# Mixture-of-experts layer: all eight experts on all rows, or the two chosen experts on gathered rows

### What is the reference?

```python
shared_act = jax.nn.silu(jnp.einsum('bsh,hd->bsd', x, shared_gate))
shared_up_out = jnp.einsum('bsh,hd->bsd', x, shared_up)
shared_out = jnp.einsum('bsd,dh->bsh', shared_act * shared_up_out, shared_down)
router_probs = jax.nn.softmax(jnp.einsum('bsh,he->bse', x, router), axis=-1)
topk_probs, topk_idx = jax.lax.top_k(router_probs, TOP_K)          # TOP_K = 2 of 8
coef = jnp.sum(jax.nn.one_hot(topk_idx, E, dtype=x.dtype) * topk_probs[..., None], axis=2)
...
gate = jnp.einsum('th,ehd->etd', x_flat, experts_gate)             # 256 to 128
up = jnp.einsum('th,ehd->etd', x_flat, experts_up)                 # 256 to 128
expert_out = jnp.einsum('etd,edh->eth', jax.nn.silu(gate) * up, experts_down)
routed = jnp.einsum('eth,te->th', expert_out, coef)
return routed.reshape(b, s, h) + shared_out
```

### Which lines change?

L1f is rewritten as three loops, one after the other, and a table in DRAM of 34,560 rows of 1 KB is added, which is written with zeros during the feed-forward part of the first layer.

1. For each batch: normalise, transpose, route, rank the logits; compute the two shared items; count by two kinds of triangular and full matrices of ones how many rows before each row chose the same expert, which gives each row two slots in the table; scatter the normalised rows there with four indirect transfers of 128 rows each. GpSimd issues them.
2. The counts give a list of 39 tiles of 256 rows, each with its expert and its place in the table. For each tile: load 256 rows, transpose and split them, gate and up with the weights of that expert (their place comes from a register), transpose the hidden values, down, evict, and store in the place of the input rows.
3. For each batch: four indirect transfers of 128 rows gather the results, and VectorE adds them to x, times the coefficients.

The coefficients' exponentials are now made by ScalarE for all batches at once, the low parts of the shared hidden values by VectorE, and the normalised rows by ScalarE.

```diff
+        self.SLOTS, self.CLEARS = 135 * 2 * P, 6
+        self.slots = nc.dram_tensor("slots", (self.SLOTS, D), F32, kind="Internal").ap()
+        self.slots_clear = self.sem("slots_clear")
...
+    ROWS = 2 * P
+    PER_E = B * S // ROWS
+    TILES = 2 * B * S // ROWS + E - 1
+    R = 3
+    LOG_BANK, PRE_BANK, GU_BANK, Y_BANK = 1, 2, 3, 5
+    TURNED_BANK, OUT_BANK = 1, 5
+    CH = 2 * TB
...
+        rows_in = c.w_ffn[:, 0:R * 2 * D].rearrange("p (r t d) -> p r t d", r=R, t=2)
+        rows_out = c.w_ffn[:, R * 2 * D:2 * R * 2 * D].rearrange("p (r t d) -> p r t d", r=R, t=2)
+        picked = c.w_ffn[:, 2 * R * 2 * D:2 * R * 2 * D + R * CH * D].rearrange("p (r i d) -> p r i d", r=R, i=CH)
...
+        def since(eng, s, n):
+            if n > 0:
+                eng.wait_ge(s, n)
+
+        def rows_of(row):
+            return c.slots[bass.ds(row, ROWS), :].rearrange("(t p) d -> p t d", p=P)
...
         @block.sync
         def _(sp):
             prefetch(sp)
+            for i in range(R):
+                sp.wait_ge(scattered[i], 16 * CH * len(range(i, B, R)))
+            sp.wait_ge(tabled, TABLE)
+            sp.wait_ge(w_split, len(PIECES))
+
+            row = {}
+
+            def load(n):
+                row[n] = sp.value_load(row_at[0:1, n:n + 1], min_val=0, max_val=c.SLOTS - ROWS)
+                since(sp, row_turned, n - R + 1)
+                sp.dma_start(rows_in[:, n % R, :, :], rows_of(row[n])).then_inc(rows_loaded[n % R], 16)
+
+            def store(n):
+                sp.wait_ge(out_done, n + 1)
+                sp.dma_start(rows_of(row[n]), rows_out[:, n % R, :, :]).then_inc(rows_stored[n % R], 16)
+
+            for n in range(TILES + R):
+                if n < TILES:
+                    load(n)
+                if n >= R:
+                    store(n - R)
...
-            step(-1, 1)
-            pe.wait_ge(w_split, PIECES)
-            batches(pe, step, 0)
...
+            for b in range(B):
+                gate_up(b, 0)
+                if b + 1 < B:
+                    turn(b + 1)
+                gate_up(b, 1)
+                prefix(b)
+                if b + 1 < B:
+                    route(b + 1)
+                down(b, 0)
+                down(b, 1)
+
+            pe.wait_ge(tabled, TABLE)
+            pe.wait_ge(w_split, len(PIECES))
+            expert = {}
+
+            def turn_rows(n):
+                pe.wait_ge(rows_loaded[n % R], 16 * (n // R + 1))
+                if n < 2:
+                    pe.wait_ge(xt_lo_done, B)
+                since(pe, row_lo_done, n - 1)
+                for k in range(KC):
+                    for t in range(2):
+                        last = pe.transpose(c.ps[:, n % 2 * 7, k * S + t * P:k * S + (t + 1) * P],
+                                            rows_in[:, n % R, t, k * P:(k + 1) * P], c.ident[:, :])
+                last.then_inc(row_turned, 1)
+
+            def expert_gate_up(n):
+                e = expert[n] = pe.value_load(expert_at[0:1, n:n + 1], min_val=0, max_val=E - 1)
+                pe.wait_ge(row_lo_done, n + 1)
+                pe.wait_ge(hid_done, 2 * B)
+                since(pe, e_hid_done, n - 1)
+                for t in range(2):
+                    rows = slice(t * P, (t + 1) * P)
+                    for k in range(KC):
+                        last = split3(pe, c.ps[:, GU_BANK + n % 2, t * G2:(t + 1) * G2],
+                                      [x[:, n % 2, k, rows] for x in xt],
+                                      [w[:, k, bass.ds(e * G2, G2)] for w in gu], k == 0, k == KC - 1)
+                last.then_inc(e_banked, 1)
+
+            def turn_hidden(n):
+                pe.wait_ge(e_hid_done, n + 1)
+                if n < 2:
+                    pe.wait_ge(placed_done, PLACE * B)
+                since(pe, ht_lo_done, n - 1)
+                for t in range(2):
+                    last = pe.transpose(c.ps[:, TURNED_BANK + n % 2, t * P:(t + 1) * P], hid_e[:, n % 2, t, :], c.ident[:, :])
+                last.then_inc(e_turned, 1)
+
+            def expert_down(n):
+                e = expert[n]
+                pe.wait_ge(ht_lo_done, n + 1)
+                if n < 2:
+                    pe.wait_ge(x_done, B)
+                since(pe, out_done, n - 1)
+                for t in range(2):
+                    rows = slice(t * P, (t + 1) * P)
+                    last = split3(pe, c.ps[:, OUT_BANK + n % 2, t * D:(t + 1) * D], [h[:, n % 2, rows] for h in ht],
+                                  [w[:, bass.ds(e * D, D)] for w in dn], True, True)
+                last.then_inc(out_banked, 1)
+
+            turn_rows(0)
+            turn_rows(1)
+            for n in range(TILES):
+                expert_gate_up(n)
+                if n + 2 < TILES:
+                    turn_rows(n + 2)
+                if n >= 1:
+                    expert_down(n - 1)
+                turn_hidden(n)
+            expert_down(TILES - 1)
...
+            for b in range(B):
+                rank(b)
+                if b >= 1:
+                    add_y(b - 1)
+                hidden(b, 0)
+                if b + 1 < B:
+                    xt_low(b + 1)
+                hidden(b, 1)
+                places(b)
+                low(b, 0)
+                low(b, 1)
+                if b < EXTRA:
+                    split(len(SHARED) + b, len(SHARED) + b + 1)
+                if b + 2 < B:
+                    stats(b + 2)
+
+            v.wait_ge(placed_done, PLACE * B)
...
+            row_low(0)
+            row_low(1)
+            for n in range(TILES):
+                expert_hidden(n)
+                if n + 2 < TILES:
+                    row_low(n + 2)
+                turned_low(n)
+
+            v.wait_ge(x_done, B)
+            v.wait_ge(powed_done, 1)
+            v.tensor_reduce(denom[:, :], powed[:, :, 0:E], X_AXIS, ALU.add).then_inc(coefs_done, 1)
+            v.wait_ge(coefs_done, 1)
+            v.reciprocal(inv[:, :], denom[:, :]).then_inc(coefs_done, 1)
+            v.wait_ge(coefs_done, 2)
+            v.tensor_tensor(coef[:, :, :], powed[:, :, E:], inv[:, :].unsqueeze(2).broadcast_to([P, NT, 2]), ALU.mult).then_inc(coefs_done, 1)
+            v.wait_ge(coefs_done, 3)
+            for b in range(B):
+                v.wait_ge(picked_in[b % R], 16 * CH * (b // R + 1))
+                for k in range(2):
+                    for t in range(TB):
+                        if k == 1:
+                            v.wait_ge(combined, CH * b + t + 1)
+                        row = c.x[:, b * TB + t, :]
+                        v.scalar_tensor_tensor(row, picked[:, b % R, 2 * t + k, :], coef[:, b * TB + t, k:k + 1], row,
+                                               ALU.mult, ALU.add).then_inc(combined, 1)
...
+            def keep_rows(n):
+                a.wait_ge(out_banked, n + 1)
+                if n >= R:
+                    a.wait_ge(rows_stored[n % R], 16 * (n // R))
+                a.activation(rows_out[:, n % R, :, :], c.ps[:, OUT_BANK + n % 2, :].rearrange("p (t d) -> p t d", t=2),
+                             ACT.Copy).then_inc(out_done, 1)
+
+            a.wait_ge(w_split, len(PIECES))
+            row_high(0)
+            row_high(1)
+            for n in range(TILES):
+                expert_silu(n)
+                if n + 2 < TILES:
+                    row_high(n + 2)
+                if n >= 1:
+                    keep_rows(n - 1)
+                turned_high(n)
+            keep_rows(TILES - 1)
+            a.wait_ge(ranked, RANK * B)
+            a.activation(powed[:, :, :], below[:, :, :], ACT.Exp).then_inc(powed_done, 1)
...
+            def rstds(b):
+                p = b % 2
+                g.wait_ge(stats_done, STATS * (b + 1))
+                since(g, xn_done, TB * (b - 1))
+                g.tensor_tensor(rstd[:, p, :], ve[:, p, :], c.neg_half[:, :], ALU.pow).then_inc(rstd_done, 1)
+                g.wait_ge(rstd_done, b + 1)
+                g.tensor_tensor(shift[:, p, :], mv[:, p, :, 0], rstd[:, p, :], ALU.mult).then_inc(shift_done, 1)
+                g.wait_ge(shift_done, 2 * b + 1)
+                g.tensor_tensor(shift[:, p, :], shift[:, p, :], c.minus_one[:, :], ALU.mult).then_inc(shift_done, 1)
+
+            def scatter(b):
+                g.wait_ge(placed_done, PLACE * (b + 1))
+                for t in range(TB):
+                    for k in range(2):
+                        at = bass.IndirectOffsetOnAxis(slots[:, b, 2 * t + k:2 * t + k + 1], 0)
+                        g.indirect_dma_start(c.slots[:, :], at, xn[:, b % R, t, :], None).then_inc(scattered[b % R], 16)
+
+            def gather(b):
+                since(g, combined, CH * (b - R + 1))
+                for i in range(CH):
+                    at = bass.IndirectOffsetOnAxis(slots[:, b, i:i + 1], 0)
+                    g.indirect_dma_start(picked[:, b % R, i, :], None, c.slots[:, :], at).then_inc(picked_in[b % R], 16)
+
+            rstds(0)
+            rstds(1)
```

(260 more changed lines are left out.)

277 lines of the change are left out of this document (126 added, 151 removed).

### What did one profiled run look like?

One profiled execution on the slowest core, in us unless ns is written; L12 is line 12 of the kernel. 1 busy time (PEld: TensorE's weight loads), 2 busy tenths in 40 slices (PEclk: granted clock), 3 DMA queues, 4 the chain that ended last, 5 costly groups with the idle time before them and its releaser, 6 DMA issues. The chain is left out here.

```text
span 2350.9 us, 45451 instructions
## 1 busy us (share of the span) xinstructions
PE 1924.0 (82%) x13714; PEld 1634.0 (70%) x13714; DVE 1716.2 (73%) x3976; ACT 1128.9 (48%) x2974; POOL 989.1 (42%) x1141
## 2 busy tenths in 40 slices
PE   3998557657888699999988999458889688888997
PEld 2776456645666499999975666358888466658996
DVE  1555899977999755556548888567777599977775
ACT  2332466654666533333325666333333366655554
POOL 0000122223666434444435565367776366642221
PEclk8999698887999899999999999769999899998998
DMA  5000000002000000000010000000000100000002
GB/s 170 1 0 18 1 1 0 0 1 68 1 0 0 18 1 1 0 0 0 0 38 1 0 0 0 19 1 0 0 0 1 36 1 0 0 1 1 0 0 72
DMA packets 27291, 26.60 MB, mean 11 GB/s; under 512 B 2545, under 2 KB 26437, under 8 KB 27205
## 3 DMA queue, kind: packets, MB, share of 16 engines
q1 hardware_dynamic: 27205, 25.54, 3.5%
HBM read 21.34 MB, written 4.19 MB: 11 GB/s over the span
## 5 line engine op out<-in xcount | busy, mean ns | idle before, releaser
L1346 POOL TENSOR_TENSOR L_prob<-L_raw,L_inv 128x512 f32<-128x512 f32 x192 | 204.4, 1064 | 292.2 <-DVE L_inv L1162 292.2
L1735 POOL TENSOR_TENSOR L1f_hid_lo<-L1f_hid,L1f_hid_hi 128x256 fp32r<-128x256 f32 x160 | 117.8, 741 | 221.3 <-ACT L1f_hid_hi L1696 221.3
L84 PE MATMUL ps<-L1f_xt_hi,L1f_w_hi 128*128 128x256 f32 x640 | 185.1, 289 | 0.3 <-DVE L1f_w_lo L1381 0.3
L1260 ACT ACTIVATE L_pt<-ps 128x512 f32<-128x512 f32 x192 | 114.7, 597 | 143.2 <-PE ps L999 139.1
L1690 ACT ACTIVATE L1f_gate<-ps 128x256 f32<-128x256 f32 x160 | 61.5, 384 | 250.8 <-PE ps L84 250.8
L84 PE MATMUL ps<-L1f_xt_hi,L1f_w_lo 128*128 128x256 f32 x640 | 180.9, 283 | 0.0
L84 PE MATMUL ps<-L1f_xt_lo,L1f_w_hi 128*128 128x256 f32 x640 | 180.9, 283 | 0.0
L1145 DVE TENSOR_REDUCE L_neg_max<-ps 128x8 f32<-128x616 f32 x192 | 152.5, 794 | 34.9 <-PE ps L983 33.8
L1614 DVE TENSOR_TENSOR L1f_hid<-L1f_gate,ps 128x256 f32<-128x256 f32 x160 | 67.2, 420 | 140.6 <-ACT L1f_gate L1690 140.6
L84 PE MATMUL ps<-L3f_xt_hi,L3f_w_hi 128*128 128x256 f32 x512 | 149.6, 292 | 5.5 <-DVE L3f_w_lo L1381 5.5
L1967 ACT ACTIVATE L3f_act<-ps,expert_b 128x256 f32<-128x256 f32 x256 | 107.3, 470 | 91.7 <-PE ps L84 90.7
(11 more groups left out here) (344 smaller groups left out, 6784.3 us busy)
## 6 DMA issues: line engine op xcount, KB each, us to landing
x_resid<-in_x SPq DMA_DIRECT2D x1, 4096.0 KB, 17.2
out_x<-x_resid SPq DMA_DIRECT2D x1, 4096.0 KB, 13.5
w_ffn<-in_w_t SPq DMA_DIRECT2D x2, 1024.0 KB, 8.9
w_ffn<-in_expert_w SPq DMA_DIRECT2D x2, 1024.0 KB, 6.5
ctx_t<-in_ctx_t SPq DMA_DIRECT2D x1, 1232.0 KB, 5.7
L0x_hq_tok<-in_ctx SPq DMA_DIRECT2D x1, 1232.0 KB
w_att<-in_W_qv SPq DMA_DIRECT2D x1, 1024.0 KB, 5.6
w_ffn<-in_experts_gate SPq DMA_DIRECT2D x2, 512.0 KB, 4.5
```

The lines of the kernel that those rows point to most:

```text
L84: last = pe.matmul(out, lhs[a], rhs[b], start=start and i == 0, stop=stop and i == 2)
L1260: a.activation(pt[:, m, :, t * P:(t + 1) * P], c.ps[:, PT_BANK + n % 2, :].rearrange("p (i s) -> p i s", i=NP), ACT.Copy).then_inc(pt_done, 1)
L1346: g_.tensor_tensor(prob[:, n, 0:HC * C64].rearrange("p (h s) -> p h s", s=C64), src[:, :, 0:C64], by.broadcast_to([P, HC, C64]), ALU.mult)
L1735: g.tensor_tensor(hid_s[1][:, r, :], hid[:, r, :], hid_s[0][:, r, :].bitcast(F32), ALU.subtract).then_inc(hid_lo_done, 1)
```

### How long did it take before?

| What | Value |
|---|---|
| time, median of three (lowest to highest) | 2354.86 us (2352.72 to 2355.65) |
| the profiled execution's own time | 2352.73 us |
| its span in the profile | 2350.9 us |
| TensorE busy | 1924.0 us (82%) |
| VectorE busy | 1716.2 us (73%) |
| ScalarE busy | 1128.9 us (48%) |
| GpSimd busy | 989.1 us (42%) |
| bytes moved, mean rate over the span | 26.60 MB, 11 GB/s |

### What was predicted before the run?

The prediction took VectorE to bound the batches, a load-store chain the tiles and GpSimd's transfers the gather: 155 + 215 + 85 + 20 = 475 us instead of 408. It predicted 2420 us, range 2320 to 2500.

### Faster or slower?

Run time went up by 6.5%.

The kernel took 2508.74 us (median of four, 2496.78 to 2513.06) against 2353.79 us before (median of four too): 1.0653 times as long, 95% interval 1.0623 to 1.0683. It is slower by 155 us, more than twice the 65 us forecast, and 9 us above the range. The profiled execution, the fastest of the four with 2496.78 us, spans 2495.0 us against 2350.9 us.

A forecast was written before the change was run, and what follows sets the result against it.

The forecast's parts named there:

- the 65 us forecast: Whole layer: predicted to take 475 us instead of 408, stated as 65 us more.
- start and 16 batches: First loop: 10 us of start plus 155 us for 16 batches of routing, shared expert and scatter.
- One overlapped loop becomes three loops in series, each with another limit: Whole layer: batches, tiles and gather run one after another, at 155, 215 and 85 us.
- The step that failed: First loop: VectorE's operations make about 9.5 us in a batch, so 16 batches take 155 us.
- The list itself: First loop: about 25 VectorE operations in a batch, for ranking, places, statistics and others, about 9.5 us together.
- The tile loop's mechanism: Tile loop: a load is issued only after an earlier tile's store, which waits for its eviction; about 5.5 us a tile.
- the forecast's terms: One tile: landing 2.8 us (4.0 queued), transposes 0.5, down projection 0.8, eviction 0.6, register load and issue 0.6.
- The load's landing: Tile loop: a load of 256 KB lands in 2.8 us, or 4.0 when queued.
- The gather: Last loop: 64 indirect transfers one after another from GpSimd, 1.2 us each, 77 us and 8 for the ends.
- The way to a faster kernel that the forecast named: Tile loop: loads land ahead, a tile costs TensorE's 3.2 us, tiles take 125 us, kernel near 2330; faster had 0.24.

### Why was the prediction wrong in size and right in direction?

The main cause of the slower kernel is the order in which two queues issue, not the routing of rows itself. With GpSimd's scalars put ahead of its scatters, the kernel took 2446.7 us; with each load put two tiles further ahead of the stores, 2395.4 us; with both, 2336.8 us, against 2508.7 us as changed and 2353.8 to 2356.1 us before. No operation, byte or matmul was left out in them. As changed, the layer lasted 553 us instead of 408.

| Part of the layer | forecast, us | measured, us | with both orders changed, us |
|---|---|---|---|
| start and 16 batches | 165 | 206 | 152 |
| table of tiles | 10 | 4 | within the next |
| 39 tiles | 215 | 257 | 148 |
| gather | 85 | 86 | 86 |
| sum | 475 | 553 | 386 |

- "One overlapped loop becomes three loops in series, each with another limit" was right. TensorE is busy 137.75 of 187, 164.60 of 257 and none of 86 us; the first two loops are bound by chains of waits, the third by GpSimd, which issues its transfers back to back.
- The step that failed is the first loop: that VectorE's operations, 9.5 us in a batch, set its pace. VectorE was busy 98.72 of 187 us, which is 6.4 us of a batch of 12.2 us. The list itself came out too long: the durations of VectorE's operations from 824 to 1008 us add up to 109.7 us, 7.3 us for each of the 15 batches in it, and some of them overlap. What set the batch was a ring that the forecast had not followed: slots, four scatters of GpSimd (5.1 us), three small operations for the scalars of a later batch (1.3), ScalarE's normalisation (1.1), TensorE's transposes of it with the products of the next batch behind them (2.1 us at the full clock, 3.3 where it was 0.58), gate, hidden values, next slots. The forecast gave the scatters of the first loop no price of their own; they lay on the path because something that others wait for was queued behind them. With the scalars issued ahead of the scatters a batch took 8.5 us. That 165 us was not further from the 206 measured is luck: at VectorE's real 6.4 us a batch the same reasoning gives some 112 us.
- The tile loop's mechanism was right, its size too small: 6.34 us a tile, not 5.5 (the forecast's terms add up to 5.3), which is as much of the miss as the first loop, 42 us and 41. By the code a load stands behind the store of the tile four before, not three, which changes no term. The load's landing was as assumed (2.7 us against 2.8). From the issue of the store to that of the load it was 1.15 us, not 0.6, and transposes and down projection took 1.4 us at the higher clock level and 2.4 at the lower, not 1.3: 5.9 us between stores in a step of the first kind, 6.95 in one of the second. The Trainium skill's page "DMA: Bandwidth & Descriptors", in the section on the anatomy of one DMA, fits a transfer on GpSimd's path by 2.0 us and its bytes at 436 GB/s, which gives an estimate of 2.6 us for 256 KB; the trace's 2.7 us, for loads issued by SP, agrees.
- The gather was right: 1.29 us from one to the next on the mean (1272.7 to 1353.8 us, 63 steps), against 1.2. No row had priced it, and 1.2 was a guess between two bounds, so the closeness is in part luck.
- The way to a faster kernel that the forecast named, loads landing ahead, is real: tiles of 3.45 us, where 3.2 was said, and 148 us for the loop with the table, where 125 and 10 were said. It alone gave 2395 us and not 2330, mainly because the first loop, with its own ring, took 213 us with its start instead of 165.
- The lower clock was not counted at all. TensorE ran at 0.74 and 0.77 in the two loops with a wait in every step, and at 0.90 and 0.96 with the same matmuls after the orders were changed. What it cost can be estimated from steps at either level. In the first loop, steps with the products at the full clock took 11.6 us and fourteen steps 12.6 on the mean, which makes some 14 us; in the tile loop a step at the higher level took 5.9 us and the mean is 6.34, which makes some 17 us. That is about 31 of the 172 us that the two orders gave; no run measured it by itself.

### What carries over to other kernels?

Work that is cut by half can still cost time when it comes as a chain. Follow each loop's ring (the chain of waits that leads from one step back to the same point in the next) once around in the order in which each queue issues, transfer queues and GpSimd included, and look for an operation that others wait for soon, queued behind one that nobody needs yet: here a 1.3 us group behind 5.1 us of scatters, and a load behind a store that waits for an eviction. Such a reorder is a few lines, and the two together decided between 6.5% slower and 0.9% faster.

### What did the hardware show that was not expected?

- An indirect transfer of 128 rows of 1 KB holds GpSimd for 0.95 us, with 0.30 us to the next one, in both directions; the first scatter of a batch took 1.29 us in the batch looked at. The rows landed 2.4 to 3.8 us after the issue of a scatter, 2.6 to 3.0 us after that of a gather.
- A load whose address comes from a register went out 1.15 us after the store before it on the same queue, though the store itself took 0.40 us of the queue. With the loads put ahead, TensorE showed such a gap too, up to 0.9 us in a tile between 1020 and 1140 us (21.8 us in 33 gaps), where the program reads the expert's number into a register. That the register reads are the cause was not tested.
- Writing 35 MB of zeros in six transfers ran at up to 386 GB/s (the mean of a slice of 62 us) beside the first layer's feed-forward part, and did not slow it: from 240 to 345 us TensorE had 444 matmuls with and without it, and L1f began at 805 us against 806.
